# Local attention: the scores of a pair's two heads issued alternately, and the second head's weighted sums issued with the next pair's first head

## The diff under test

The two heads' scores were two runs of matmuls, one after the other; they now alternate, range by range, on the two halves of the partitions. A step's sums were two runs, head 0 before `turn(t, 1)` and head 1 after the outputs; they are now one run in which head 1 of unit t-1 alternates with head 0 of unit t. So the bank of sums holds a different pair of heads in each step; there are nine copies of it (`slot`) instead of eight, the first and last of half the partitions, and the rows of the output weights are laid out to match. Outputs are taken in the order 1 to 7, then 0.

```diff
--- before.py
+++ after.py
@@ -983,9 +983,12 @@
 
         return slice(part * lay.pairs, (part + 1) * lay.pairs)
 
-    def outputs_in(t):
-
-        return range(min(UNITS - 1, max(0, 2 * (t - 4))), min(UNITS - 1, max(0, 2 * (t - 3))))
+    def slot(t):
+
+        return l * (UNITS + 1) + t
+
+    OUT_ORDER = (*range(1, UNITS), 0)
+    OUT_IN = {4: (1, 2), 5: (3, 4), 6: (5,), 7: (6,), 8: (7, 0)}
 
     def v_bank(j):
         return (t_ps, o_ps)[j % 2]
@@ -1029,7 +1032,7 @@
                     pe.wait_ge(sem.v_copied[j % 2], (v_done + j) // 2)
                 u = j // 2 - 4
                 if u > 0:
-                    pe.wait_ge(*((sem.turned_copied, 2 * unit(u)), (sem.out_copied, unit(u)))[j % 2])
+                    pe.wait_ge(*((sem.turned_copied, 2 * unit(u)), (sem.out_copied, slot(u)))[j % 2])
                 first = k0 + c * qc
                 pe.matmul(v_bank(j)[0:kc, :], r.ys[:, first:first + kc], r.w_v[s][:, half * BT:(half + 1) * BT], start=True, stop=True
                           ).then_inc(sem.v_made, 1)
@@ -1052,24 +1055,27 @@
                                    r.pair_sum[:, :], start=True, stop=True, skip_group_check=True)
                 mm.then_inc(sem.q_norm_made, 1)
 
-            def score(u, part):
+            def score(u):
+
                 n = unit(u)
-                if part == 0:
-                    pe.wait_ge(sem.k_final, n + 1)
-                    pe.wait_ge(sem.summed, 2 * n + 2)
-
-                if u > 0:
-                    pe.wait_ge(sem.exponentiated, 2 * n - 1 + part)
-                bank = s_ps[part]
-                pe.matmul(bank[:, 0:lay.cols], r.ident_bf[:, :], r.mask_bf[:, mask], start=True, stop=False, skip_group_check=True)
-                rows = slice(64 * part, 64 * part + 64)
+                pe.wait_ge(sem.k_final, n + 1)
+                pe.wait_ge(sem.summed, 2 * n + 2)
+                for part in range(2):
+
+                    if u > 0:
+                        pe.wait_ge(sem.exponentiated, 2 * n - 1 + part)
+                    pe.matmul(s_ps[part][:, 0:lay.cols], r.ident_bf[:, :], r.mask_bf[:, mask], start=True, stop=False,
+                              skip_group_check=True)
                 for c in range(lay.chunks):
                     jj, odd = c // 2, c % 2
-                    mm = pe.matmul(bank[64 * odd:64 * odd + qc, jj * kc:(jj + 1) * kc],
-                                   r.q_rot[rows, n % 2, s0 + c * qc:s0 + (c + 1) * qc],
-                                   r.k_rot[rows, n % 2, k0 + c * qc:k0 + c * qc + kc],
-                                   start=False, stop=True, skip_group_check=True)
-                mm.then_inc(sem.scored, 1)
+                    for part in range(2):
+                        rows = slice(64 * part, 64 * part + 64)
+                        mm = pe.matmul(s_ps[part][64 * odd:64 * odd + qc, jj * kc:(jj + 1) * kc],
+                                       r.q_rot[rows, n % 2, s0 + c * qc:s0 + (c + 1) * qc],
+                                       r.k_rot[rows, n % 2, k0 + c * qc:k0 + c * qc + kc],
+                                       start=False, stop=True, skip_group_check=True)
+                        if c == lay.chunks - 1:
+                            mm.then_inc(sem.scored, 1)
 
             def turn(u, part):
                 n = unit(u)
@@ -1081,29 +1087,32 @@
                     mm = pe.transpose(t_ps[0:kc, g * P:(g + 1) * P], r.probs[:, n % 3, part, g * kc:(g + 1) * kc], r.ident[:, :])
                 mm.then_inc(sem.turned, 1)
 
-            def attend(u, part):
-                n = unit(u)
-                pe.wait_ge(sem.turned_copied, 2 * n + part + 1)
-                if part == 0:
-
-                    wait(pe, sem.out_copied, n)
-                    pe.wait_ge(sem.v_copied[1], values_by(u))
-                head = 2 * u + part
+            def attend(t):
+
+                heads = [(u, part) for u, part in ((t - 1, 1), (t, 0)) if there(u)]
+                for u, part in heads:
+                    pe.wait_ge(sem.turned_copied, 2 * unit(u) + part + 1)
+                wait(pe, sem.out_copied, slot(t))
+                if there(t):
+                    pe.wait_ge(sem.v_copied[1], values_by(t))
                 for c in range(lay.chunks):
                     first = c // 2 * P + c % 2 * 64
-                    mm = pe.matmul(o_ps[64 * part:64 * part + 64, c * qc:(c + 1) * qc], r.v_win[0:kc, c, head * DH:(head + 1) * DH],
-                                   r.turned_sb[0:kc, part, first:first + qc], start=True, stop=True, skip_group_check=True)
+                    for u, part in heads:
+                        head = 2 * u + part
+                        mm = pe.matmul(o_ps[64 * part:64 * part + 64, c * qc:(c + 1) * qc], r.v_win[0:kc, c, head * DH:(head + 1) * DH],
+                                       r.turned_sb[0:kc, part, first:first + qc], start=True, stop=True, skip_group_check=True)
                 mm.then_inc(sem.attended, 1)
 
-            def project_out(units):
-                for u in units:
-                    pe.wait_ge(sem.out_copied, unit(u) + 1)
-                    if u == 0:
+            def project_out(t):
+
+                for j in OUT_IN.get(t, ()):
+                    pe.wait_ge(sem.out_copied, slot(j if j > 0 else UNITS) + 1)
+                    if j == OUT_ORDER[0]:
 
                         pe.wait_ge(sem.k_logged, unit(UNITS - 1))
-                    mm = pe.matmul(k_banks[0][:, 0:nq], r.wo[s][:, u, :], r.attn[:, u, 0:nq], start=u == 0, stop=u == UNITS - 1,
+                    mm = pe.matmul(k_banks[0][:, 0:nq], r.wo[s][:, j, :], r.attn[:, j, 0:nq], start=j == OUT_ORDER[0], stop=j == OUT_ORDER[-1],
                                    skip_group_check=True)
-                    if u == UNITS - 1:
+                    if j == OUT_ORDER[-1]:
                         mm.then_inc(sem.projected_out, 1)
 
             pe.wait_ge(sem.wD_loaded[s], 16 * W_DMAS * (l // 2 + 1))
@@ -1115,21 +1124,16 @@
                 if there(t):
                     turn(t, 0)
                 if there(t + 2):
-                    score(t + 2, 0)
-                    score(t + 2, 1)
+                    score(t + 2)
+                if t >= 0:
+                    attend(t)
                 if there(t):
-                    attend(t, 0)
                     turn(t, 1)
                 if there(t + 4):
                     norms_k(t + 4)
-
-                if there(t):
-                    project_out(outputs_in(t))
-                if there(t):
-                    attend(t, 1)
+                project_out(t)
                 if there(t + 4):
                     norms_q(t + 4)
-            project_out((UNITS - 1,))
 
         @block.scalar
         def _(act):
@@ -1182,14 +1186,15 @@
                                        accum_out=r.sums[:, n % 2, i:i + 1])
                 e.then_inc(sem.exponentiated, 1)
 
-            def copy_out(u):
-                n = unit(u)
-                act.wait_ge(sem.attended, 2 * n + 2)
-                act.copy(r.attn[:, u, 0:nq], o_ps[:, 0:nq]).then_inc(sem.out_copied, 1)
+            def copy_out(t):
+
+                act.wait_ge(sem.attended, slot(t) + 1)
+                rows = slice(0, 64) if t == 0 else slice(64, P) if t == UNITS else slice(0, P)
+                act.copy(r.attn[rows, t % UNITS, 0:nq], o_ps[rows, 0:nq]).then_inc(sem.out_copied, 1)
 
             act.preload_act_table_set("natural_log_exp_and_others")
             for t in STEPS:
-                if there(t - 1):
+                if t >= 1:
                     copy_out(t - 1)
                 if there(t + 4):
                     square(t + 4)
@@ -1204,6 +1209,7 @@
                 if there(t + 2):
                     exponentials(t + 2, 0)
                     exponentials(t + 2, 1)
+            copy_out(UNITS)
 
         @block.vector
         def _(dve):
@@ -1271,7 +1277,7 @@
                 n = unit(u)
                 dve.wait_ge(sem.turned, 2 * n + part + 1)
 
-                wait(dve, sem.attended, 2 * (n - 1) + part + 1)
+                wait(dve, sem.attended, slot(u + part))
                 cols = lay.pairs * P
                 dve.tensor_copy(r.turned_sb[0:kc, part, 0:cols], t_ps[0:kc, 0:cols]).then_inc(sem.turned_copied, 1)
 
@@ -1920,7 +1926,8 @@
     w = inputs['L1_ffn_Wqkv']
     d['w_qk'] = w[:, :, 0:2 * INNER].reshape(DEPTH, P, 2, INNER)[:, :, ::-1]
     d['w_v'] = w[:, :, 2 * INNER:]
-    d['w_out'] = inputs['L1_ffn_Wo'].reshape(DEPTH, UNITS, P, P).transpose(0, 2, 1, 3)
+    heads = inputs['L1_ffn_Wo'].reshape(DEPTH, UNITS, 2, DH, P)
+    d['w_out'] = np.concatenate([heads[:, :, 0], np.roll(heads[:, :, 1], 1, axis=1)], 2).transpose(0, 2, 1, 3)
     qs, ks = inputs['L1_ffn_q_scale'], inputs['L1_ffn_k_scale']
     d['qk_scale_cols'] = np.stack([np.tile(a, (1, 2)).T for a in (ks, qs)], 2)
     b1 = np.zeros((P, DEPTH, 6), np.float32)
```

## What the kernel has to compute

```python
# L1_ffn: 6 layers, each: local attention over 16 heads of 64, then a feed-forward
q = l2norm(q) * qs; k = l2norm(k) * ksc            # then rotary tables on both
sim  = einsum('bhwie,bhwje->bhwij', bq, bk2) * 8    # a window of 32 sees itself and the one before
attn = softmax(where(mask, -max, sim), -1)
out  = einsum('bhwij,bhwje->bhwie', attn, bv2)
out  = out.transpose(0, 2, 1, 3).reshape(b, n, INNER)
return out @ Wo                                     # INNER = 1024, Wo 1024 x 128
```

## Baseline

| | before |
|---|---|
| median of 3 (lowest, highest) | 1128.51 us (1126.38, 1131.97) |
| the profiled execution: span of the slowest core | 1121.2 us (cores 1101.4 to 1121.2) |
| TensorE busy (PE) | 865.3 us, 77% |
| VectorE, ScalarE, GpSimd busy | 699.1, 539.5, 257.0 us |
| six local layers with their feed-forwards | about 560 to 1110 us of the span |
| idle of weight loads before `attend` (L1094), for `turned_sb` | 48.2 us, 73 times |
| idle of ScalarE before `copy_out` (L1188), for the sums | 62.1 us, 35 times |

### Its profile

One profiled execution on the slowest core, in us unless ns is written; L12 is line 12 of the kernel. 1 busy time (PEld: TensorE's weight loads), 2 busy tenths in 40 slices (PEclk: granted clock), 3 DMA queues, 4 the chain that ended last, 5 costly groups with the idle time before them and its releaser, 6 DMA issues. The chain is left out here.

```text
span 1121.2 us, 17760 instructions; the slowest of 8 cores (1101.4 to 1121.2 us)
## 1 busy us (share of the span) xinstructions
PE 865.3 (77%) x6075; PEld 474.4 (42%) x6075; DVE 699.1 (62%) x1676; ACT 539.5 (48%) x1505; POOL 257.0 (23%) x294
## 2 busy tenths in 40 slices
PE   2500642885493999999799979989998997998997
PEld 1200520232220232322356655665565575566575
DVE  4499569796394787870374547635754763763763
ACT  2400220565200555558475637744763773773773
POOL 1900019100200000000044304520540540350330
PEclk9855755696755999999798989997998998998998
DMA  4000000400553000000051006202410610510210
GB/s 129 1 0 0 1 1 0 134 1 0 119 58 35 1 1 1 2 1 1 7 166 42 19 1 168 55 1 63 120 30 4 156 44 1 153 39 1 55 34 5
DMA packets 31581, 46.26 MB, mean 41 GB/s; under 512 B 6610, under 2 KB 26995, under 8 KB 30596
## 3 DMA queue, kind: packets, MB, share of 16 engines
q1 hardware_dynamic: 29460, 44.07, 16.4%
q10 hardware_dynamic: 1968, 1.05, 0.4%
q0 software_dynamic: 64, 0.01, 0.0%
HBM read 24.31 MB, written 2.10 MB: 24 GB/s over the span
## 5 line engine op out<-in xcount | busy, mean ns | idle before, releaser
L817 DVE TENSOR_REDUCE part_max<-psum 128x1 f32<-128x512 f32 (+3 forms) x256 | 147.3, 634 | 49.0 <-PE psum L714 41.9
L810 ACT ACTIVATE weights<-psum 128x936 f32<-128x936 f32 (+3 forms) x128 | 110.8, 884 | 130.4 <-PE psum L736 116.5
L1180 ACT ACTIVATE probs<-psum,neg_max,q_scale 128x86 f32<-128x86 f32 (+5 forms) x320 | 130.1, 424 | 42.7 <-DVE neg_max L1259 42.7
L714 PE MATMUL psum<-k_all,q_all 96*128 96x512 bf16 (+3 forms) x256 | 103.4, 427 | 39.4 <-DMA q_all<-query_parts 14.8
L1230 DVE TENSOR_TENSOR products<-psum,tabs 128x464 f32<-128x464 f32 (+5 forms) x192 | 89.5, 526 | 69.0 <-ACT sq_k L1150 34.6
L1094 PE MATMUL psum<-turned_sb,v_win 86*64 86x54 f32 (+5 forms) x1280 | 96.3, 229 | 15.5 <-DVE turned_sb L1276 13.9
L1094 PEld LDWEIGHTS psum<-turned_sb,v_win 86*64 86x64 f32 (+5 forms) x1280 | 83.9, 140 | 50.7 <-DVE turned_sb L1276 48.2
L1315 POOL TENSOR_TENSOR probs<-probs,inv_sums 128x344 f32<-128x344 f32 (+5 forms) x96 | 62.8, 654 | 130.5 <-DVE inv_sums L1268 79.7
L1276 DVE COPY turned_sb<-psum 86x512 f32<-86x512 f32 (+5 forms) x96 | 57.1, 594 | 56.7 <-PE psum L1081 56.5
L1319 POOL MEMSET products<- 128x64 f32 x6 | 0.9, 152 | 382.4 <-POOLq L1800 249.8
L1022 PE MATMUL psum<-ys,w_qk 128*128 128x464 f32 (+5 forms) x192 | 76.8, 525 | 11.5 <-PEq L1343 9.1
(11 more groups left out here) (238 smaller groups left out, 1635.7 us busy)
## 6 DMA issues: line engine op xcount, KB each, us to landing
w_qk<-in_w_qk SPq DMA_DIRECT2D x6, 1024.0 KB
swapped<-products SPq DMA_DIRECT2D x32, 116.0 KB, 2.3
swapped<-products SPq DMA_DIRECT2D x32, 108.0 KB, 2.3
swapped<-products SPq DMA_DIRECT2D x32, 98.0 KB, 2.2
w_v<-in_w_v SPq DMA_DIRECT2D x6, 512.0 KB
wo<-in_w_out SPq DMA_DIRECT2D x6, 512.0 KB
swapped<-products SPq DMA_DIRECT2D x32, 90.5 KB, 2.5
swapped<-products SPq DMA_DIRECT2D x32, 81.5 KB, 2.2
```

The source lines that it names most:

```text
L714: mm = pe.matmul(bank[:, 0:keys], r.q_all[0:MAX_ROW, h, qt * P:(qt + 1) * P], r.k_all[0:MAX_ROW, h, kb * BT:kb * BT + keys], start=True, s ...
L810: act.activation(r.weights[:, i % 4, :, q0:BT], r.pairs[i % 2][:, :, q0:BT], ACT.Exp).then_inc(sem.exp_done, 1)
L817: dve.tensor_reduce(r.part_max[:, a, qt, kb:kb + 1], max_bank(m, i)[1][:, 0:max_keys(qt, kb)], AX.X, ALU.max).then_inc(sem.part_max_done, 1)
L1180: e = act.activation(r.probs[:, n % 3, part, g * kc:(g + 1) * kc], s_ps[part][:, g * kc:(g + 1) * kc], ACT.Exp, bias=r.neg_max[:, n % 2, i ...
```

## On the chip

Faster: a run takes 3.3% less time than it did.

With the change the kernel took 1090.29 us (median of 4 runs, 1087.78 to 1099.29) against 1130.24 us (4 runs) for the kernel before on the same chip: a ratio of 0.9674, 95% interval 0.9618 to 0.9731. Measured again later beside the kernel before (1126.02 us) it took 1086.91 us: 0.9674, interval 0.9632 to 0.9716. So it is 3.3% faster, 37 to 40 us; 1095 us was forecast. Ratios and intervals are formed from fast executions alone (in a slow one the cores of a die show a lower granted clock and take some per cent longer, whatever the kernel), and are not exactly the quotients of the medians given beside them.

A forecast was written before the change was run, and what follows sets the result against it. TensorE was taken to bound most local-layer steps; 0.8 us a step with values and 0.76 us without, over 6 x 8 steps, make 37 us, taken as 33: 1128.5 - 33 = 1095 us, range 1074 to 1119.

The forecast's parts named there:

- The sums, forecast to come every 38 ns: Sums of both heads in local layers: alternating column halves brings records near 38 ns from 63 ns, 0.6 us a step.
- Head 1's sums no longer wait: Head 1's sums in local layers: no wait for a copy of their own step, perhaps 0.3 us saved a step.
- no longer overlap the query norms: Head 1's sums in local layers: their overlap with the query norms is lost, 0.2 us back.
- 48.2 us in 73 waits: Waits before the change, most of them head 1's sums waiting for a copy of their own step, expected to go.
- The scores, forecast at 0.1 us a step: Scores in local layers: already alternating column halves every 42 ns, so little to gain, 24 x 5 ns = 0.1 us.
- Steps with values save 0.8 us: Local-layer steps with values, 8.52 us before and bounded by TensorE: 0.8 us of TensorE time saved a step.
- without values a loop through ScalarE and VectorE allows 0.76 us: Local-layer steps without values, 7.33 us before: a second loop, only about 0.76 us shorter, caps the saving at 0.76 us.
- The last two steps of a layer gain little: Last two steps of each layer: a bare chain of transposes, copies and sums, so little gain.
- layers 0 and 1: Layers 0 and 1, which have 8 ranges: forecast to gain a little more than the 6 x 8 steps' 37 us.
- The way to the other side: Halves share the array no better, longer TensorE idle brings the lower clock: about 1136 us; chance of slower 0.07.

## Afterwards

### Why the prediction was nearly right, and which terms of it were not

The forecast was 1095 us, 33 us less. The change took 37 to 40 us off, by the mechanism that was argued: matmuls on opposite halves of the array go through it together. But the terms were off in both directions, and that their sum came near is in part luck. Below, a unit is a pair of heads and a step is one turn of the pipeline; in a step with values TensorE also multiplies out the values.

*The sums, forecast to come every 38 ns instead of 63 ns, 0.6 us a step.* This is the main cause, and it was larger. With only the sums merged and alternating, and the scores as before, the kernel took 1084.48 us against 1126.10 us, a ratio of 0.9626 (0.9568 to 0.9684); the full change has 0.9674 (0.9632 to 0.9716). The 24 records of both heads take 0.85 us, one every (0.92 - 0.22)/23 = 30 ns, where a run of 12 took 0.84 us: 0.83 us less than two such runs. This splits in two. Put in one place but issued head after head they take 1.33 us, and the kernel 1110.86 us (0.984, 0.9756 to 0.9924); alternating takes them to 0.85 us. So standing side by side gives the first 0.35 us and alternation the other 0.48 us of TensorE's time, in the kernel's time about 1.6% and 2.1% (the 1.6% with what the new place does to the wait and the norms, next). The forecast had no term for the first.

*Head 1's sums no longer wait, forecast at 0.3 us a step, and no longer overlap the query norms, 0.2 us back.* Both were of the right kind and mis-sized. The end of a step without values, before (core 5; the next projection starts at 819.03 us) and with the change (core 2; the next at 789.83 us):

```profile
816.94 0.82 PE L1042 MATMUL psum<-sq_k,ones_head 128*128 128x392 f32 x2
...
817.89 0.73 PE L1094 MATMUL psum<-turned_sb,v_win 92*64 92x60 f32 x9
```

```profile
817.88 0.60 PEld L1094 LDWEIGHTS psum<-turned_sb,v_win 92*64 92x64 f32 x9 [0.75 <-DVE turned_sb L1276]
```

```profile
788.63 0.82 PE L1045 MATMUL psum<-sq_k,ones_head 128*128 128x392 f32 x2
789.38 0.52 PE L1054 MATMUL psum<-pair_sum,sq_q 128*64 128x2 f32 x12
```

The group behind the key norms starts 0.95 us after them before and 0.75 us after them now: 0.20 us of waiting is gone. The 0.75 us of idle time beside those sums' weight loads is longer because part of it was hidden behind matmuls; the forecast's 48.2 us in 73 waits are idle time of weight loads too. Head 1's sums and the query norms together took 1.14 us, and the norms alone take 0.45 us, so those sums had cost 0.69 us and not 0.84: 0.15 us is given back. With 0.83 us for the sums and 0.05 us more ahead of them this makes the 0.83 us of that step (7.33 to 6.50 us). The waits before the sums' line stayed, at 63.8 us (62.1 before), in 68 pieces for 100: the second wait of a step went, the first grew.

*The scores, forecast at 0.1 us a step because they already alternate column halves.* Wrong for TensorE: a step's masks and scores went from 1.67 to 0.96 us, read from their start to the next group's. Before (core 5) and with the change (core 2):

```profile
806.67 0.28 PE L1064 MATMUL psum<-mask_bf,ident_bf 128*128 128x276 bf16 x1
...
808.34 0.91 PE L1094 MATMUL psum<-turned_sb,v_win 92*64 92x60 f32 x12
```

```profile
757.50 0.40 PE L1067 MATMUL psum<-mask_bf,ident_bf 128*128 128x276 bf16 x2
...
758.46 0.93 PE L1045 MATMUL psum<-sq_k,ones_head 128*128 128x392 f32 x2
```

0.50 us of that came with the two mask matmuls standing together, shown by a kernel that kept that and issued the scores head after head (1.17 us), and 0.21 us with alternating over the four quarters. Nearly right for the kernel: with the scores changed alone it took 1125.22 us, ratio 0.9957 (0.9914 to 1.0), and adding them to the sums moved nothing that the intervals can tell.

Where the scores' 0.7 us go can be read step by step. These are steps of layer 2 at full clock, in us; the third column is the shortest over the cores:

| | masks and scores | start of unit 1 to start of unit 5 | step with values | step without | last projection to end of attention |
|---|---|---|---|---|---|
| before | 1.67 | 25.03 | 8.52 | 7.33 | 28.16 |
| scores alone | 0.96 | 24.89 | 8.36 | 7.33 | 26.93 |
| sums merged, in runs | 1.67 | 24.19 | 8.09 | 6.99 | 26.66 |
| sums alone | 1.67 | 23.97 | 7.58 | 6.50 | 24.50 |
| the change | 0.96 | 23.93 | 7.10 | 6.50 | 24.31 |

The third column holds three steps whose scores take 0.71 us less, and between sums alone and the change it is no shorter; the step with values keeps 0.48 us.

In that stretch TensorE comes to the first transposes early and stands there. The change, core 2:

```profile
766.83 1.88 PE L1037 MATMUL psum<-w_v,ys 128*92 128x512 f32 x4
770.08 0.50 PE L1087 MATMUL psum<-ident,probs 128*92 128x128 f32 x3 [1.37 <-ACT v_win L1145]
...
772.25 1.54 PE L1102 MATMUL psum<-turned_sb,v_win 92*64 92x60 f32 x12 [0.80 <-DVE turned_sb L1282]
```

The wait is for ScalarE's copy of the values at 769.35 us, behind its exponentials; they wait for VectorE's maxima. With sums alone (core 3) TensorE came to the same point 1.1 us later in the layer (its unit 4 starts 22.35 us after unit 0, the change's 21.27 us) and did not stand:

```profile
772.03 1.88 PE L1037 MATMUL psum<-w_v,ys 128*92 128x512 f32 x4
773.81 0.50 PE L1084 MATMUL psum<-ident,probs 128*92 128x128 f32 x3
```

The transposes start 25.50 us after unit 0 with sums alone, and 25.89 us with the change. The same happens twice near the layer's end. The change, core 2; unit 7's projection starts at 789.83 us:

```profile
801.09 0.51 PE L1087 MATMUL psum<-ident,probs 128*92 128x128 f32 x3 [0.62 <-POOL probs L1321]
...
804.82 0.49 PE L1087 MATMUL psum<-ident,probs 128*92 128x128 f32 x3
806.53 0.92 PE L1102 MATMUL psum<-turned_sb,v_win 92*64 92x60 f32 x24 [1.22 <-DVE turned_sb L1282]
```

And with sums alone, core 3; unit 7's projection starts at 792.31 us:

```profile
803.59 0.50 PE L1084 MATMUL psum<-ident,probs 128*92 128x128 f32 x3
...
808.02 0.49 PE L1084 MATMUL psum<-ident,probs 128*92 128x128 f32 x3
809.21 0.92 PE L1099 MATMUL psum<-turned_sb,v_win 92*64 92x60 f32 x24 [0.69 <-DVE turned_sb L1280]
```

Counted from those projections, the transposes of unit 5 start at 11.26 and 11.28 us: the first 0.7 us is gone, into a wait for GpSimd. Those of unit 6 start at 14.99 and 15.71 us, so the second 0.7 us is there, but the sums behind them start at 16.70 and 16.90 us: 0.5 us of it went into the wait for VectorE's copy.

*Steps with values save 0.8 us; without values a loop through ScalarE and VectorE allows 0.76 us.* The second held within 0.07 us: 7.33 to 6.50 us, and ScalarE's 0.76 us of idle time before the square went to nothing. The first was mis-sized: 1.42 us (8.52 to 7.10), as the order, the alternation of the sums and the scores gave 0.43, 0.51 and 0.48 us one after the other.

*The last two steps of a layer gain little.* This held: in layer 2 the stretch from unit 6's transposes to the end of attention went from 10.05 to 9.32 us, 0.4 us a step. But the stretch from the last projection to unit 6's transposes, three steps that the forecast had at 0.76 us each, lost 3.12 us (18.11 to 14.99 us): 2.40 us of it with the sums alone (15.71 us) and the other 0.72 us with the scores added, of which the last two steps gave back 0.52 us. Here no projection stands in the loop, and every matmul that is saved shortens the step until a wait for GpSimd or VectorE comes, as in the rows above.

The sum itself, 0.76 us or a little more in all 6 x 8 steps, made 37 us, and the forecast took only 4 us off, though two steps in eight that gain little are 12 x 0.77 = 9 us. What it counted too high there, it had too low in the steps with values, in these three steps and in layers 0 and 1; this part is luck.

*The way to the other side: alternating halves share the array no better, and TensorE's longer wait brings the lower clock, 1136 us.* The first condition failed (30 ns a record against 63 ns). The second came in part. TensorE did stand longer in one piece, and was at times granted 1.2 GHz right after: above, the sums at 772.25 us took 1.54 us for 12 records where 0.91 us is usual, behind waits of 1.37 and 0.80 us, and the granted clock from 772.3 to 775.6 us was 0.50. In the attention stages the cores of the profiled executions spent on average 15 us at that level before, 22 us with sums alone, 47 us with scores alone, and 36 and 30 us in two executions of the change. The granted clock over the whole kernel, averaged over the eight cores of each execution behind the ratios, says the same: 0.854 to 0.861 before (13 executions) against 0.843 to 0.852 with scores alone (8), and 0.855 to 0.861 with sums alone (4) against 0.845 to 0.850 and 0.851 to 0.856 with the change (4 and 5). So alternating the scores over the four quarters does lower the clock, as the kernel with the scores changed alone shows. By which wait it does so is not shown: the kernel whose scores alternate by row halves only, which has 0.50 of the 0.71 us, kept 0.858 to 0.860 (3), and the one meant to test it, with the first two units' scores issued head after head, gave TensorE back only 0.21 us and had 0.848 to 0.854 (5).

In time it is small. The shortest of the eight cores' times for each layer, added up over the six layers, fell from 456.1 to 418.8 us in one execution of the change and to 419.5 us in the other, by 37.3 and 36.6 us, about the 37 us that the forecast summed before it took 33 us; the medians over the cores fell from 464.4 to 434.1 and 429.6 us, by 30.3 and 34.8 us. An estimate from these differences is that 2 to 7 us went to lower clocks, those of two cores in the last section included. With the scores alone the shortest times fell by 6.7 us (to 449.4 us) and the medians not at all (465.7 us): by this comparison the clock took back there what TensorE saved.

Left open: some 3 us of the gain lie outside the attention stages (feed-forwards and the end: 95.0 us before, 91.1 and 92.4 us after), which no run explains.

### What to carry to other kernels

Matmuls that use half the array's rows or columns should be issued next to matmuls of the same kind on the other half, and matmuls of the full array next to each other: here that was worth 0.83 us on 1.68 us of sums (0.15 us of it given back, as the second run had overlapped the query norms) and 0.71 us on 1.67 us of scores. Before counting such a saving, ask at each step who will be waited for next: the same half microsecond counted in full where the sums stood behind the wait, and for little or nothing where the scores stood in front of it, where it also came with more time at the lower clock. A run with one half of a two-part change alone finds the half that does nothing.

### What the runs showed of the hardware

Two matmuls on opposite halves overlapped whether they differ in column half (sums: one record every (0.91 - 0.22)/11 = 63 ns in a run on one half, 30 ns alternating) or in row half (scores: 24 records in 0.84 us by either kind), and on four quarters 24 records took 0.63 us. The Trainium skill, page "TensorEngine Tiling (Array Packing)", section "Key Properties", states that different tiles can load weights and multiply in parallel; the traces agree.

Two runs overlap even when they are issued one after the other, if nothing of the full array stands between them. With the sums in one place and in runs, from 796.49 us on (core 0), the view from 797.21 us on has this row:

```profile
796.98 0.91 PE L1099 MATMUL psum<-turned_sb,v_win 92*64 92x60 f32 x15
```

That is the whole second run of 12, beginning 0.49 us after the first, and 3 records of the first that had not started when it began. In the scores issued head after head the second head's first record starts 0.22 us after the first head's first, whose last starts at 0.45 us.

A full-array matmul between two runs takes this overlap away: the same 2 masks and 24 score records took 1.67 us as mask, run, mask, run and 1.17 us as two masks and two runs; the same 24 sums 1.68 us in two places, with transposes between, and 1.33 us in one. By the starts of the single records about 0.31 us of the first difference and 0.23 us of the second are the overlap of the two runs, an estimate from where the second run would have begun after the first run's last record; the rest, some 0.1 to 0.2 us, is left for the changes between full and half array themselves. The same section says that a change of tiling mode drains TensorE; that fits both, but the price of one change is not known from these runs.

In the profiled execution of the change, cores 0 and 1 had a granted clock that is neither of the two usual ones for about 145 us each. In a stretch of it, busy time by engine with the granted clock of TensorE as PEclk, for core 0 and then core 2:

```profile
655.00:739.00 84.00, 79.65 (x812) 46.82 (x810) 49.24 (x124) 53.98 (x191) 34.23 (x36) 0.81 0.29 75
```

```profile
655.00:739.00 84.00, 73.09 (x815) 45.22 (x815) 52.12 (x131) 58.39 (x201) 34.28 (x36) 0.96 0.28 73
```

On cores 0 and 1 a step with values of layer 2 took 8.07 us then and one without 7.05 us, against 7.10 and 6.50 us on core 2. The Trainium skill, page "TensorE: Matmul & The Clock Gate", Part 1, section "Seeing it yourself", tells of a peak-current limiter that takes a whole die to 13/16 of its clock. The measured 0.81 agrees with that ratio; that only two of the die's four cores showed it here does not agree with the whole die, and the measurement decides.
